# A two-layer transformer with experts on one core: wider score maxima, and the second attention in two interleaved passes over resident rows

## The chip, the core and the metric

The kernel runs on one core of a Trainium2 chip. The metric is the time of one execution on the device in microseconds (us); the time of a kernel is the median of its runs.

## The reference

8192 tokens (32 sequences of 256, width D = 128) go through two layers, each an attention and a feed-forward with 8 experts. The first attention takes its softmax over the sequences (axis 1 of `hbqk` is the batch): a maximum over 32 values for each pair of query and key. The second attention has a band mask in place of a softmax and a layer norm behind it. The first layer gives each token one expert, the second gives it two of 8 and a shared feed-forward of width 512.

```python
    x = L0_attn_x
    xn = _layernorm(x)
    x = x + attn0(xn) + ffn0(xn)      # 16 heads of 8; softmax over the batch; top-1 experts, relu
    xn = _layernorm(x)
    x = x + attn1(xn) + ffn1(xn)      # band mask, then layer norm; shared FFN + top-2 experts, silu
# attn0
    scores = jnp.einsum('bqhd,bkhd->hbqk', Q, K)
    attn = jax.nn.softmax(scores, axis=1)
    heads = jnp.einsum('hbqk,bkhd->bqhd', attn, V)
# attn1
    scores = jnp.einsum('bid,bjd->bij', q, k) / scale * band_mask
    out = _layer_norm(jnp.einsum('bij,bjd->bid', scores, v), ln_w, ln_b)
# ffn1
    top_k_gates, top_k_idx = jax.lax.top_k(xn @ gate_w.T, 2)
```

## The kernel before

The code is one function of stages, each a block with an instruction list for each engine and a barrier at its end. Engines meet through counting semaphores only: `wait_ge` on one engine, `then_inc` on the other. A tile is 512 tokens (NT = 16 tiles, four sub-tiles of 128 tokens each, NS = 64 sub-tiles in all).

**First attention** (105 to 811.6 us). 64 units, four for each of the 16 heads (two halves of the queries by two of the keys). A unit holds 128 x 128 x 32 scores. PE computes its scores twice. `s1_group` (L713) writes 8 sequences into one of two halves of the PSUM tile `pA`, and DVE takes their maxima (`group_max`, L818); four groups make a unit, and `unit_max` (L826) reduces the four results to the negated maximum `nm`. ACT and POOL split `nm` into two bf16 parts (L902, L946). `s2_group` (L725, L730) computes the scores again with the maximum subtracted into `pB`, four sequences at a time, and ACT takes the exponential (L920). DVE sums over the sequences in two halves (`half_sum`, L834) and takes the reciprocal (L840), POOL normalises (L961), and PE multiplies by the values (`pv_group`, L740). The order on DVE in a unit is maximum 0, half sum, maxima 1 to 3, `unit_max`, half sum, reciprocal. On PE one group of `s1` stands ahead of each pair of `s2` groups.

**Between** (811.6 to 1004.9 us): block tables and pad rows for the first layer's experts, and these experts.

**Stage d** (1004.9 to 1375 us): second attention, shared feed-forward and routing 1, tile by tile. SP loads three pieces a tile, two tiles ahead: L1335 the first attention's output, L1337 the experts' rows `d_ye`, L1339 the input `x`. For each tile:
- DVE: `first_sum` (L1477 adds `d_ye`, L1480 adds PE's projection, L98/L103 row statistics), `choose` (L1500 to L1509 with `first_of_largest`, L199 to L203, for each of the two choices), `norm` (L1489 tags, L1492), values (L1539), masks (L1544, L1548), `finish` of the tile before (L1521 to L1527), the shared output added (L1553), the attention output copied out of PSUM (L1557), `assign_rows` (L218 to L224), and the output's statistics (L98/L103). This is one list in program order, and the next tile's `first_sum` and `norm` stand in it between the steps of this tile.
- PE: projection (L1351) of the next tile, four `up` matmuls (L1375), queries and keys (L1388), values (L1395), scores (L1402), `down` (L1413), transpose (L1358) of the next tile, row counts (L212, L213), `attend` (L1422 to L1426), logits (L1366) of the next tile.
- ACT: `silu` (L1453), queries and keys out of PSUM (L1462), `copy_xT` (L1445) and a second copy of the normalised rows (L1447) with another tag.
- POOL: `inverse_deviation` (L109, L111) for the next tile, the 8 scatters of the tile before (L1579: each sends 128 rows to the places that routing chose), `inverse_deviation` for the output.

**Routing 1's block** (1375 to 1398.7 us): DVE makes the tables of blocks (L532 to L569), POOL scatters the pad rows (L524, 8 of them). Then the experts of layer 1 (1398.7 to 1682.1 us) and the last sum (1682.1 to 1726.2 us) follow.

Of the kernel before, what the change touches and what calls it, by code (L numbers as in the profile page):

```python
# [4 lines left out]
F32 = mybir.dt.float32  # L5
# [101 lines left out]
def inverse_deviation(pool, mv, rstd, eps, mhalf, added, count):  # L107

    pool.tensor_tensor(rstd, mv[:, :, 1], eps[:], ALU.add).then_inc(added, 1)  # L109
    pool.wait_ge(added, count + 1)  # L110
    return pool.tensor_tensor(rstd, rstd, mhalf[:], ALU.pow)  # L111


def layer_kernel(nc, x, Wq, bq, Wk, bk, Wv, bv, Wo, bo, gate0_w, gate0_b, w1_0, b1_0, w2_0, b2_0,
# [23 lines left out]
    with ctx:  # L138
# [22 lines left out]
        mhalf = sb("mhalf", [P, SUB])  # L161
        below = sb("below", [P, P])
        ones = sb("ones", [P, P])
        thr = sb("thr", [P, E, NS * TOPK])
        blk = sb("blk", [P, NB1, E])
        row0 = sb("row0", [P, NS], U32)
        dest0 = sb("dest0", [P, NS], U32)
        dest1 = sb("dest1", [P, TOPK, NS], U32)
# [11 lines left out]

        class Routing:
            pass

        def routing_tiles(pre, stack, top):
            r = Routing()
            r.lg = sb(pre + "_lg", [P, SUB, E], F32, stack)
            r.oh = [sb(f"{pre}_oh{i}", [P, SUB, E], F32, stack) for i in range(top)]
            r.hit = sb(pre + "_hit", [P, SUB, E], F32, stack) if top > 1 else r.oh[0]
            r.lg2 = sb(pre + "_lg2", [P, SUB, E], F32, stack) if top > 1 else None
            r.m = [sb(f"{pre}_m{i}", [P, SUB], F32, stack) for i in range(top)]  # L190
            r.c = [sb(f"{pre}_c{i}", [P, SUB], F32, stack) for i in range(top)]
            r.rowf = sb(pre + "_rowf", [P, SUB], F32, stack)
            r.rk = sb(pre + "_rk", [P, SUB, E], F32, stack)
            r.pick = sb(pre + "_pick", [P, SUB, E], F32, stack)
            return r

        def first_of_largest(dve, link, lg, oh, m, c, n):

            link(dve.tensor_reduce(m, lg[:], AX.X, ALU.max))  # L199
            link(dve.tensor_tensor(oh[:], lg[:], m.unsqueeze(2).broadcast_to([P, n, E]), ALU.is_equal))  # L200
            link(dve.tensor_tensor(oh[:], oh[:], prio[:].unsqueeze(1).broadcast_to([P, n, E]), ALU.mult))
            link(dve.tensor_reduce(c[:], oh[:], AX.X, ALU.max))
            link(dve.tensor_tensor(oh[:], oh[:], c[:].unsqueeze(2).broadcast_to([P, n, E]), ALU.is_equal))  # L203

        def count_rows(pe, hit_done, counted, routed, links, t, rt, pG):


            pe.wait_ge(hit_done, t + 1)
            if started(t, 1):
                pe.wait_ge(routed, links * t)  # L210
            hit = rt.hit[:].rearrange("p n e -> p (n e)")
            nc.tensor.matmul(pG[:, 0, 0, :], below[:], hit, start=True, stop=True)  # L212
            nc.tensor.matmul(pG[:, 1, 0, :], ones[:], hit, start=True, stop=True).then_inc(counted, 1)  # L213

        def assign_rows(dve, link, rt, pG, free, rows):

            for j in range(SUB):
                link(dve.tensor_copy(rt.rk[:, j, :], free[:]))  # L218
                link(dve.tensor_tensor(free[:], free[:], pG[:, 1, 0, j * E:(j + 1) * E], ALU.add))
            link(dve.tensor_tensor(rt.rk[:], rt.rk[:], pG[:, 0, 0, :].rearrange("p (n e) -> p n e", e=E), ALU.add))  # L220
            for oh, row in zip(rt.oh, rows):
                link(dve.tensor_tensor(rt.pick[:], oh[:], rt.rk[:], ALU.mult))
                link(dve.tensor_reduce(rt.rowf[:], rt.pick[:], AX.X, ALU.add))
                link(dve.tensor_copy(row, rt.rowf[:]))  # L224
# [10 lines left out]
        with ExitStack() as ph:  # L235
# [7 lines left out]
            zero = sb("zero", [P, SUB], F32, ph)  # L243
# [66 lines left out]
            def _(pool):  # L310
# [44 lines left out]
                pool.iota(thr[:], [[0, E], [P, NS * TOPK]], base=0, channel_multiplier=0,  # L355
                          allow_small_or_imprecise_dtypes=True)
                pool.iota(blk[:], [[1, NB1], [0, E]], base=0, channel_multiplier=0,
                          allow_small_or_imprecise_dtypes=True)
                for i in range(TOPK):
                    pool.iota(dest1[:, i, :], [[TOPK, NS]], base=i, channel_multiplier=TOPK * NS)  # L360
# [133 lines left out]
        def blocks(pre, calls, free, start, xs, eb, bs, nb, ph):  # L494
# [7 lines left out]
            need = sb(pre + "need", [P, E, NS * TOPK], F32, ph)  # L502
            nblk = sb(pre + "nblk", [P, E], F32, ph)
            end = [sb(f"{pre}end{i}", [P, E], F32, ph) for i in range(2)]
            past = sb(pre + "past", [P, nb, E], F32, ph)
            mine = sb(pre + "mine", [P, nb, E], F32, ph)
            first = sb(pre + "first", [P, nb, E], F32, ph)
# [5 lines left out]
            def pad_steps(pool):  # L513
# [7 lines left out]
                               fill[:, E:E + SPARE, :]).then_inc(r_dma, 16)  # L521
                pool.wait_ge(r_pad, calls + 1)
# [6 lines left out]
            def table_steps(dve):  # L529
                link = chain(dve, r_link, calls * BLOCK_LINKS)  # L530
                dve.wait_ge(r_lane, calls + 1)
                link(dve.tensor_scalar(padf[:], free[:], lanes[:], None, ALU.add))  # L532
                dve.tensor_copy(pad[:], padf[:]).then_inc(r_pad, 1)

                link(dve.tensor_tensor(cnt[:], free[:], region[:], ALU.subtract))
                link(dve.tensor_tensor(need[:], cnt[:].unsqueeze(2).broadcast_to([P, E, NS * TOPK]),
                                       thr[:], ALU.is_gt))
                link(dve.tensor_reduce(nblk[:], need[:], AX.X, ALU.add))
                link(dve.tensor_copy(end[0][:], nblk[:]))
                cur, step = 0, 1  # L540
                while step < E:
                    a, b = end[cur], end[1 - cur]
                    dve.tensor_copy(b[:, 0:step], a[:, 0:step])
                    link(dve.tensor_tensor(b[:, step:], a[:, step:], a[:, 0:E - step], ALU.add))
                    cur, step = 1 - cur, 2 * step
                last = end[cur]

                link(dve.tensor_tensor(past[:], blk[:, 0:nb, :],
                                       last[:].unsqueeze(1).broadcast_to([P, nb, E]), ALU.is_ge))
                link(dve.tensor_reduce(ebf[:], past[:], AX.X, ALU.add))  # L550
                dve.memset(eb[:, nb:], 0)
                link(dve.tensor_scalar(eb[:, 0:nb], ebf[:], float(E - 1), None, ALU.min))
                dve.tensor_scalar(mine[:, :, 0:1], past[:, :, 0:1], -1.0, 1.0, ALU.mult, ALU.add)
                link(dve.tensor_tensor(mine[:, :, 1:E], past[:, :, 0:E - 1], past[:, :, 1:E], ALU.subtract))

                link(dve.tensor_tensor(nblk[:], last[:], nblk[:], ALU.subtract))
                link(dve.tensor_tensor(first[:], blk[:, 0:nb, :],
                                       nblk[:].unsqueeze(1).broadcast_to([P, nb, E]), ALU.subtract))
                link(dve.tensor_scalar(first[:], first[:], float(P), None, ALU.mult))
                link(dve.tensor_tensor(first[:], first[:], region[:].unsqueeze(1).broadcast_to([P, nb, E]),  # L560
                                       ALU.add))
                link(dve.tensor_tensor(first[:], first[:], mine[:], ALU.mult))
                link(dve.tensor_reduce(bsf[:], first[:], AX.X, ALU.add))

                link(dve.tensor_tensor(ebf[:], blk[:, 0:nb, 0], last[:, E - 1:E].broadcast_to([P, nb]),
                                       ALU.subtract))
                link(dve.tensor_scalar(ebf[:], ebf[:], float(P), float(E * REG), ALU.mult, ALU.add))
                link(dve.tensor_tensor(ebf[:], ebf[:], past[:, :, E - 1], ALU.mult))
                link(dve.tensor_tensor(bs[:], bsf[:], ebf[:], ALU.add))  # L569
            return pad_steps, table_steps  # L570


# [3 lines left out]
        with ExitStack() as ph:  # L576
            qk = sb("qk", [KROWS, 2, 2, T], BF16, ph)

            GM = 2 * BG
# [29 lines left out]
            b_rt = sem("b_rt")  # L609
# [1123 lines left out]
```

## Time and profile before

| | us |
|---|---|
| median of 3 runs | 1731.65 (1730.65 to 1733.9) |
| profiled execution | 1728.17 |
| its span | 1726.2 |

Around the span of the profiled execution lie 2.0 us. In the span PE is busy for 1422.5 us (82%), DVE for 1242.7 (72%), POOL for 1031.5 (60%), ACT for 886.4 (51%). A busy share over the whole span says little here, since the limit changes from stage to stage: a stage is read from the busy times of its own stretch, from the list of one period in it, and from what ended the idle time ahead of an instruction (in brackets, "<-" and the releaser).

### The profile page before, as it was taken

Reading aid. Unit: us, or ns where it says so; the run is one execution under the profiler, and the core shown is the slowest. Engines: PE = TensorE matmul, PEld = TensorE weight load, DVE = VectorE, ACT = ScalarE, POOL = GpSimd, SP = SyncE. Lnnn points to the kernel's source line nnn. Section 1 sums busy time; section 2 is a strip of 40 time slices with the busy share of each in tenths; the row PEclk is TensorE's granted clock in tenths of the full one; section 3 lists DMA queues with packets and bytes.
Section 4 is the critical chain, followed back from the end, with each engine's and each line's share of the span. In section 5 each row is a group of like instructions: output and inputs, shape, how many; then the busy total and the mean of one; then the engine's idle time right before and its main releaser. Section 6 shows DMA issues by size and latency. Waiting matters only on the chain. (4 is left out here: it accounts for less than half of the span.)

```text
span 1726.2 us, 41972 instructions
## 1 busy us (share of the span) xinstructions
PE 1422.5 (82%) x14758; PEld 1101.9 (64%) x14759; DVE 1242.7 (72%) x2603; ACT 886.4 (51%) x1437; POOL 1031.5 (60%) x746
## 2 busy tenths in 40 slices
PE   7868999999999999995399948888888359999970
PEld 5545666666666666663399936666666259999970
DVE  5569999999999999994465637777777553333328
ACT  7728888888888888883144412222222124444430
POOL 7626888888888888888344414455454444444440
PEclk9959999999999999997699969888988679999995
DMA  7962333333333333211633221111110022222218
GB/s 229 304 177 78 82 82 82 82 81 81 81 81 81 81 84 86 74 26 23 200 89 102 72 80 61 63 61 61 64 62 25 25 61 67 64 67 67 63 53 292
DMA packets 113329, 155.19 MB, mean 90 GB/s; under 512 B 18080, under 2 KB 84896, under 8 KB 108576
## 3 DMA queue, kind: packets, MB, share of 16 engines
q1 hardware_dynamic: 88352, 115.03, 23.9%
q0 software_dynamic: 13600, 28.45, 5.0%
q10 hardware_dynamic: 11232, 9.73, 1.7%
q8 instruction: 96, 1.57, 0.4%
q14 instruction: 49, 0.40, 0.1%
HBM read 95.33 MB, written 57.82 MB: 89 GB/s over the span
## 5 line engine op out<-in xcount | busy, mean ns | idle before, releaser
L920 ACT ACTIVATE Ex<-pB 128x512 f32<-128x512 f32 x512 | 515.0, 1082 | 83.9 <-PE pB L730 78.8
L961 POOL TENSOR_TENSOR V<-Ex,R 128x4096 f32<-128x4096 f32 x64 | 474.4, 7413 | 98.3 <-DVE R L840 98.3
L818 DVE TENSOR_REDUCE mg<-pA 128x128 f32<-128x1024 f32 x256 | 297.5, 1204 | 3.7 <-PE pA L713 3.4
L834 DVE TENSOR_REDUCE Z<-Ex 128x64 f32<-128x2048 f32 x128 | 290.7, 2273 | 4.6 <-ACT Ex L920 4.5
L730 PEld LDWEIGHTS pB<-qk 72*128 72x128 bf16 x2048 | 157.8, 97 | 122.4 <-issue 1.1
L725 PE MATMUL pB<-mh,identb 128*128 128x512 bf16 x512 | 196.7, 384 | 36.2 <-ACT Ex L920 34.9
L1112 POOL DMA_INDIRECT y_d<-x1yb,x1xb x136 | 130.4, 959 | 152.0 <-DVE x1yb L1227 78.0
L730 PE MATMUL pB<-qk 72*128 72x128 bf16 x2048 | 199.0, 219 | 0.0
L725 PE MATMUL pB<-ml,identb 128*128 128x512 bf16 x512 | 194.0, 379 | 0.0
L740 PE MATMUL pO<-V,Vh 128*8 128x128 f32 x4096 | 161.2, 278 | 12.7 <-POOL V L961 12.7
L713 PE MATMUL pA<-qk 72*128 72x128 bf16 x2048 | 162.4, 224 | 8.6 <-DVE mg L818 4.9
L713 PEld LDWEIGHTS pA<-qk 72*128 72x128 bf16 x2048 | 118.6, 99 | 66.1 <-DVE mg L818 33.7
L1227 DVE COPY x1yb<-x1pY 128x128 f32<-128x128 f32 x136 | 39.7, 292 | 160.6 <-issue 82.6
L1579 POOL DMA_INDIRECT xs_d<-d_xn,d_idx x128 | 127.3, 995 | 38.1 <-issue 38.1
L1135 PE MATMUL x1pU<-x1xT,x1w1s 128*128 128x128 f32 x1088 | 145.9, 277 | 0.0
L1146 PE MATMUL x1pY<-w2T,x1hT 128*128 x1088 | 143.8, 275 | 1.6 <-ACT x1hT L1184 1.6
L1135 PEld LDWEIGHTS x1pU<-x1xT,x1w1s 128*128 128x128 f32 x1088 | 133.3, 193 | 0.9
L1146 PEld LDWEIGHTS x1pY<-w2T,x1hT 128*128 128x128 f32 x1088 | 132.4, 192 | 1.9 <-issue 1.8
L1184 ACT ACTIVATE x1hT<-x1pU 128x512 f32<-128x512 f32 x136 | 81.3, 598 | 90.1 <-PE x1pU L1135 80.2
L1112 POOL DMA_INDIRECT y_d<-x0yb,x0xb x72 | 69.0, 959 | 87.1 <-DVE x0yb L1224 45.8
L740 PEld LDWEIGHTS pO<-V,Vh 128*8 128x8 f32 x4096 | 88.0, 90 | 40.8 <-POOL V L961 13.8
L109 POOL TENSOR_TENSOR d_rs<-d_mv,eps 128x4 f32<-128x4 f32 x32 | 11.3, 352 | 165.3 <-DVE d_mv L103 165.3
(232 smaller groups left out, 2446.2 us busy)
## 6 DMA issues: line engine op xcount, KB each, us to landing
qk<-qs_d SPq DMA_DIRECT2D x96, 192.0 KB
qk<-ks_d SPq DMA_DIRECT2D x96, 192.0 KB
x1xb<-xs_d SPq DMA_DIRECT2D x136, 64.5 KB
f_ye<-y_d SPq DMA_DIRECT2D x16, 512.0 KB, 4.0
qs_d<-parts SPq DMA_DIRECT2D x16, 384.0 KB, 3.0
ks_d<-parts SPq DMA_DIRECT2D x16, 384.0 KB, 3.1
x0xb<-xs_d SPq DMA_DIRECT2D x72, 64.5 KB
xn_d<-xn SPq DMA_DIRECT2D x16, 258.0 KB, 3.3
```

The source lines that it names most:

```text
L713: ins = nc.tensor.matmul(pA[:, g % 2, c, :], qk[:, s, 1, kc * HT + tok:kc * HT + tok + P], qk[:, s, 0, qh * HT + tok:qh * HT + tok + P], s ...
L725: nc.tensor.matmul(pB[:, g % 2, :, :], identb[:], m[:, j, :].unsqueeze(1).broadcast_to([P, BG, P]), start=(i == 0), stop=False, skip_group ...
L730: ins = nc.tensor.matmul(pB[:, g % 2, c, :], qk[:, s, 1, kc * HT + tok:kc * HT + tok + P], qk[:, s, 0, qh * HT + tok:qh * HT + tok + P], s ...
L740: ins = nc.tensor.matmul(pO[32 * c:32 * c + DK, g, :], Vh[:, s, kc * B + BG * g + c, :], En[:, j % 2, BG * g + c, :], start=(kc == 0 and g ...
L818: dve.tensor_reduce(mg[:, :, g], pA[:, g % 2, :, :].rearrange("p b q -> p q b"), AX.X, ALU.max).then_inc(b_red, 1)
L834: dve.tensor_reduce(Z[:, q], Ex[:, j, q, :], AX.X, ALU.add).then_inc(b_sum, 1)
L920: act.activation(Ex[:, j, :, BG * g:BG * (g + 1)].rearrange("p q b -> p b q"), pB[:, g % 2, :, :], ACT.Exp).then_inc(b_exp, 1)
L961: pool.tensor_tensor(En[:, j % 2, :, :].rearrange("p b q -> p q b"), Ex[:, j, :, :], R[:, j % 2, :].unsqueeze(2).broadcast_to([P, P, B]), ...
L1112: pool.indirect_dma_start(out=y, out_offset=bass.IndirectOffsetOnAxis(xb[:, q, D:DR].bitcast(U32), 0), in_=yb[:, q, :], in_offset=None).th ...
L1135: ins = nc.tensor.matmul(pU[q % 2][:, c // 2, c % 2 * P:(c % 2 + 1) * P], w1s[:, q % 4, c * P:(c + 1) * P], xT[:, q % 2, :], start=True, s ...
L1146: ins = nc.tensor.matmul(pY[q % 2][:].unsqueeze(1), hT[:, q % 2, c, :], w2L[:, bass.ds(e, 1), c, :], start=(c == 0), stop=(c == HC - 1))
L1579: pool.indirect_dma_start(out=xs1_d, out_offset=bass.IndirectOffsetOnAxis(idx[:, q, i, j:j + 1], 0), in_=xn[:, q, i, j, :], in_offset=None ...
```

## The change

**First attention.** A group of `s1` has 16 sequences in place of 8, so a unit has two maxima of 2048 elements a partition in place of four of 1024, and `unit_max` reduces two results in place of four. `pA` is one buffer of four banks; before, it was two of two banks. `s1_group` waits for the maximum just before it, no longer for the one before that. On PE a group of 16 matmuls stands ahead of the first and of the fifth `s2` group. On DVE: maximum 0, half sum, maximum 1, `unit_max`, half sum, reciprocal.

**Stage d** becomes 80 slices, five for each tile. The first pass (projection, sums, norm, transpose, logits) takes a tile a slice and ends with slice 15; the second pass of tile k (queries, keys, values; up; scores; down; attend) lies in slices 5k to 5k + 4. The transposed rows of all tiles stay in the space of the first layer's expert weights, the normalised rows in `xn`; loads run four tiles ahead. POOL adds `d_ye`. ACT normalises, both the rows and the attention's output, the latter straight out of PSUM, with a shift that POOL works out. The copies L1447 and L1557 and the DVE steps L1492 and L1521 go. Between the scatters of the first and of the second choice POOL rewrites the tags, behind a wait for the scatters.

**Routing 1** is done in two batches of 32 sub-tiles, whose DVE steps are spread over slices 8 to 24. The 128 scatters follow in slices 16 to 79, two a slice. The pad rows come at the end of stage d, the tables in slices 31, 36 and 41, and the block of its own goes. The tables' constants `thr` and `blk` are broadcast.

```diff
-            GM = 2 * BG
+            GM = 4 * BG
-            pA = pb("pA", [P, 2, GM, P], ph)
+            pA = pb("pA", [P, GM, P], ph)
                 def s1_group(n, s, qh, kc, g):
-                    if not isinstance(n, int) or n >= 2:
-                        pe.wait_ge(b_red, n - 1)
+                    if not isinstance(n, int) or n >= 1:
+                        pe.wait_ge(b_red, n)
                         for g in range(0, NBG, 2):
-                            s1(g // 2)
+                            if g % (NBG // NM) == 0:
+                                s1(g // (NBG // NM))
                         if more:
                             group_max(u + 2, 1)
-                            group_max(u + 2, 2)
-                            group_max(u + 2, 3)
                             unit_max(u + 2, (j + 2) % 4)
...
             @block.tensor
+                for i in range(SLICES * NT):
+                    k, p = i // SLICES, i % SLICES
+                    if i < NT:
+                        if i + 3 < NT:
+                            project(i + 3)
+                        transpose(i)
+                    if p == 0:
+                        queries_keys(k)
+                        values(k)
+                    elif p < 3:
+                        up(k, 2 * p - 2)
+                        up(k, 2 * p - 1)
+                    elif p == 3:
+                        scores(k)
+                        if k in ROUTE_AT:
+                            count_hits(k, ROUTE_AT.index(k))
+                        down(k, 0)
+                    else:
+                        if k in ROUTE_AT:
+                            count_prior(ROUTE_AT.index(k))
+                        down(k, 1)
+                        attend(k)
+                    if i < NT:
+                        logits(i)
...
             @block.vector
+                for i in range(SLICES * NT):
+                    k, p = i // SLICES, i % SLICES
+                    if i + 3 < NT:
+                        first_sum(i + 3)
+                    if p == 0:
+                        if k >= 1:
+                            out_statistics(k - 1)
+                        take_values(k)
+                    elif p == 3:
+                        mask(k)
...
+                    elif p == 4:
...
+                        if k >= 1:
+                            finish(k - 1)
+                        add_shared(k)
...
             @block.gpsimd
+                for i in range(SLICES * NT):
+                    k, p = i // SLICES, i % SLICES
+                    if i + 4 < NT:
+                        add_experts(i + 4)
+                    if i + 3 < NT:
+                        deviation(i + 3)
+                    if p == 1 and k >= 1:
+                        out_deviation(k - 1)
+                    if i == NT - 4:
+                        pad_fill(pool)
+                    if i >= 16:
+                        for m in range(2 * (i - 16), 2 * (i - 16) + 2):
+                            scatter(m)
+                out_deviation(NT - 1)
+                pad_rows(pool)
```

`out_statistics(k)` waits for `attend(k)`, and `out_deviation(k)` for `out_statistics(k)`; `add_shared(k)` waits for `down(k)`, `values(k)` and `take_values(k)` write and read the PSUM tile `pV` that `down` shares; `norm_out(k)` on ACT waits for `out_deviation(k)`, stands behind the last `silu` of tile k + 1, and `attend(k + 1)` waits for it.

## Rows read from the trace of the kernel before

**Rows 1.** Stretches by stage: engines' busy us (instructions), PE clock granted, DMA share, GB/s.
```profile
105.00:811.60 706.60, 649.02 (x9210) 423.74 (x9214) 675.97 (x519) 552.26 (x655) 567.20 (x192) 0.98 0.31 79
1004.90:1375.00 370.10, 291.41 (x1600) 225.50 (x1600) 263.65 (x1104) 79.17 (x129) 171.84 (x192) 0.84 0.18 58
1375.00:1398.70 23.70, 0.00 (x0) 0.00 (x0) 16.96 (x28) 0.00 (x0) 13.19 (x12) 0.50 0.15 47
```
**Rows 2.** Timeline, DVE, one unit of the first attention: start, us, engine, line, form.
```profile
406.43 1.16 DVE L818 TENSOR_REDUCE mg<-pA 128x128 f32<-128x1024 f32 x1
407.51 2.27 DVE L834 TENSOR_REDUCE Z<-Ex 128x64 f32<-128x2048 f32 x1
...
413.20 0.69 DVE L826 TENSOR_REDUCE nm<-mg 128x128 f32<-128x512 f32 x1
...
416.99 1.16 DVE L818 TENSOR_REDUCE mg<-pA 128x128 f32<-128x1024 f32 x1
```
**Rows 3.** Groups by line: busy us, mean ns, idle us ahead of them and its releaser.
```profile
L818 DVE TENSOR_REDUCE mg<-pA 128x128 f32<-128x1024 f32 x256 | 297.5, 1204 | 3.7 <-PE pA L713 3.4
```
**Rows 4.** Timeline, first attention: the first four maxima and `s1` groups.
```profile
111.49 4.71 DVE L818 TENSOR_REDUCE mg<-pA 128x128 f32<-128x1024 f32 x4
112.77 2.16 PE L713 MATMUL pA<-qk 72*128 72x128 bf16 x16 [1.84 <-DVE mg L818]
```
**Rows 5.** Timeline, DVE, stage d: the first load's end, and one step of two successive tiles.
```profile
1011.02 0.69 DVE L1477 TENSOR_TENSOR x<-x,d_ye 128x512 f32<-128x512 f32 x1 [15.60 <-DMA x<-in_L_attn_x_dram]
...
1230.89 0.69 DVE L1557 COPY d_o<-d_pM 128x512 f32<-128x512 f32 x1 [3.05 <-remote]
...
1251.95 0.69 DVE L1557 COPY d_o<-d_pM 128x512 f32<-128x512 f32 x1 [3.10 <-remote]
```
**Rows 6.** Timeline, PE, stage d at full clock: f32 matmuls (two records each).
```profile
1236.51 1.88 PE L1375 MATMUL d_pH<-d_xnT,w1T 128*128 128x512 f32 x4
1238.23 1.05 PE L1395 MATMUL d_pV<-wqkv,d_xnT 128*128 128x128 f32 x8
1239.12 1.50 PE L1402 MATMUL d_pM<-d_qkT 128*128 128x128 f32 x12
```
**Rows 7.** POOL's scatters by source: durations in ns, minimum/median/maximum, first and last start.
```profile
L1579 POOL DMA_INDIRECT xs_d<-d_xn,d_idx x128: 955/962/1404, 1047.3 to 1374.0; - x128
```
**Rows 8.** Groups by line, POOL, as in rows 3.
```profile
L961 POOL TENSOR_TENSOR V<-Ex,R 128x4096 f32<-128x4096 f32 x64 | 474.4, 7413 | 98.3 <-DVE R L840 98.3
L524 POOL DMA_INDIRECT xs_d<-r1fill,r1pad x8 | 10.2, 1274 | 2.4 <-issue 2.4
L111 POOL TENSOR_TENSOR d_rs<-d_rs,mhalf 128x4 f32<-128x4 f32 x32 | 33.2, 1038 | 2.5
L109 POOL TENSOR_TENSOR d_rs<-d_mv,eps 128x4 f32<-128x4 f32 x32 | 11.3, 352 | 165.3 <-DVE d_mv L103 165.3
```
**Rows 9.** Timeline, stage d, tile 0 (no scatters yet), then tile 5, POOL's scatters among them.
```profile
1035.40 0.60 PE L1358 MATMUL d_pC<-ident,d_xn 128*128 128x128 f32 x4
1036.04 0.59 ACT L1445 COPY d_xnT<-d_pC 128x512 f32<-128x512 f32 x1 [5.64 <-PE d_pC L1358]
...
1132.59 1.03 POOL L1579 DMA_INDIRECT xs_d<-d_xn,d_idx  x1 [0.18 <-issue]
...
1138.10 0.60 PE L1358 MATMUL d_pC<-ident,d_xn 128*128 128x128 f32 x4
...
1141.59 0.96 POOL L1579 DMA_INDIRECT xs_d<-d_xn,d_idx  x1 [0.30 <-issue]
...
1144.05 0.69 DVE L1553 TENSOR_TENSOR x<-d_pY,x 128x512 f32<-128x512 f32 x1 [3.60 <-remote]
1144.11 0.59 ACT L1445 COPY d_xnT<-d_pC 128x512 f32<-128x512 f32 x1 [11.01 <-remote]
```
**Rows 10.** Waits, 1060 to 1370 us: who waited for what, us in total, times, longest.
```profile
ACT d_xnT L1445 <- remote: 138.3, 13, 12.3
```
**Rows 11.** Stretch after the wait of rows 9, columns as in rows 1.
```profile
1147.00:1150.00 3.00, 3.00 (x10) 1.97 (x10) 2.62 (x16) 0.00 (x0) 0.14 (x1) 0.50 0.00 0
```

More of the change, by code:

```diff
@@ L179, in layer_kernel @@
         V = sb("V", [P, H, NS, DK], F32, vstack)
[L181 to L224, printed above, removed]
@@ L527, in pad_steps, with table_parts @@
                 pool.wait_ge(r_dma, 16 * (E + 1) * (calls + 1))
-            def table_steps(dve):
+            def table_parts(dve):
                 link = chain(dve, r_link, calls * BLOCK_LINKS)
[L531 to L569, printed above, removed]
@@ L1028, in _ @@
             def _(dve):
-                table_steps(dve)
+                for part in table_parts(dve):
+                    part()
                 dve.wait_ge(c_s, 16 * SMALL)
@@ L1468, in _, with norm, copy_xT @@
-                copy_xT(0, 0)
-                sweep(NT, body, 4)
+                def norm(t):
+                    q = t % 4
+                    act.wait_ge(d_rs, t + 1)
+                    for j in range(SUB):
+                        ins = act.activation(xn[:, t * SUB + j, 0:D], rows_of(t)[:, j, :], ACT.Identity,
+                                             bias=shift[:, q, j:j + 1], scale=rs[:, q, j:j + 1])
+                    ins.then_inc(d_xn, 1)
+                def copy_xT(t):
+                    act.wait_ge(d_tr, t + 1)
+                    act.copy(xnT_of(t), pX[:].rearrange("p j n -> p (j n)")).then_inc(d_xT, 1)
@@ new lines, in norm_out @@
+                def norm_out(k):
+                    s = k % 2
+                    act.wait_ge(d_rs2, k + 1)
+                    if k >= 2:
+                        act.wait_ge(d_acc, k - 1)
+                    for j in range(SUB):
+                        ins = act.activation(o[:, s, j, :], pO[:, j, :], ACT.Identity,
+                                             bias=shift2[:, s, j:j + 1], scale=rs2[:, s, j:j + 1])
+                    ins.then_inc(d_on, 1)
+                norm(0)
+                norm(1)
@@ new lines, in _ @@
+                for i in range(SLICES * NT):
+                    k, p = i // SLICES, i % SLICES
+                    if i < NT:
+                        copy_xT(i)
+                    if p == 0:
+                        if k >= 1:
+                            act.wait_ge(d_s, 2 * k)
+                        for n in range(2):
+                            act.wait_ge(d_qk, 2 * k + n + 1)
+                            act.activation(qkT[:, n, :], pM[:, n, :], ACT.Identity,
+                                           bias=bqk1[:, n:n + 1]).then_inc(d_qks, 1)
+                    elif p < 3:
+                        silu(k, 2 * p - 2)
+                        silu(k, 2 * p - 1)
+                        if p == 2 and k >= 1:
+                            norm_out(k - 1)
+                    if i + 2 < NT:
+                        norm(i + 2)
+                    if i < NT:
+                        copy_logits(i)
```

579 lines of the change are left out of this document (333 added, 246 removed).

## The prediction

> **What bounds the kernel now.** I read first the busy times by stage, then one period of the engine that is busiest in a stage, then what ended its idle time.
>
> In the first attention DVE is busy for 675.97 of 706.60 us and PE for 649.02 [rows 1]. One unit takes 416.99 − 406.43 = 10.56 us [rows 2], and no row there carries idle time; ahead of all 256 maxima together DVE idled 3.7 us [rows 3]. So DVE's list sets this stage, and PE is near behind.
>
> In stage d no engine is full: PE 291.41, DVE 263.65, POOL 171.84 of 370.10 us [rows 1]. The period there is 1251.95 − 1230.89 = 21.06 us a tile, of which DVE waits 3.10 us in one place, with the releaser "remote" [rows 5]: by the profile no engine had anything left to do. The timelines of two tiles show what that is [rows 9]. In tile 0, without scatters, ACT's copy starts 1036.04, right after PE's transposes. In tile 5 the transposes end at 1138.10 + 0.60 = 1138.70, the copy starts at 1144.11: 5.4 us late. In between, POOL's 8 scatters run back to back from 1132.59, one each (1141.59 − 1132.59)/7 = 1.29 us, and the last ends at 1142.55; DVE's L1553, which waits for PE too, starts at 1144.05. PE's signals came about 1.5 us after the run of scatters ended. The waits view counts this 13 times [rows 10]. I call it **the hold**. Behind it PE is left cold: it was granted half its clock (0.50) from 1147 to 1150 [rows 11], the lower of its two levels, 1.2 GHz.
>
> Routing 1's block is 23.70 us with nothing on PE [rows 1].
>
> **The change, part by part.**
>
> *Wider maxima.* Four maxima of 1024 elements (1.16 each) become two of 2048, the size of a half sum, 2.27 [rows 2]: 4.64 → 4.54 by durations, about 0.20 less by starts, since an overlap at each end counts too. `unit_max` halves: from 2.27 us for 2048 elements and 0.69 for 512 an element costs 1.58/1536 = 1.03 ns, so 256 fewer save 0.26. Together 0.36 to 0.46 a unit; I take 0.43, nearer the starts, as DVE is gapless: 62 units × 0.43 = 26.7 us. Against it: in the first two units there is nothing to cover the new alternation. Four maxima with their matmuls overlapped took 4.71 us; 16 matmuls alone took 2.16 us there [rows 4], so four serial pairs lose some 4 us. Later the 16 matmuls (half of 2.16 at full clock, 1.1 us) must lie under the half sum between two maxima, 2.27 us, and under the rest of the unit, about 3.5 us: cover with 1.2 and 2.4 us to spare. Net **−23** us (bounds −18 and −28).
>
> *Routing 1's block goes.* Its DVE work, 16.96 us, moves under POOL and PE work of the second pass. Pads stay at the end: 8 × (1.27 + 0.30) ≈ 10.5 to 12.6 us by the pads of this block [rows 8], or by the scatters of 0.96 [rows 7] 10.2; I take 10.5, as nothing on DVE runs beside them any more, and 3.2 us to the experts' first load.
>
> *First pass.* Loads land at 1011.0 [rows 5]; then one chain (POOL's add 0.9, projection 1 to 2, sum and statistics 2.2, deviation 2.1, four norms 1.7, transposes and signals), with each step's start of a cold engine about 13 us, an estimate between their sum, 9, and twice that; nothing covers it: slice 0 on PE near 1024.5. A 512-column matmul costs 0.86 us (1238.23 − 1236.51 over two), four of 128 columns 0.89 [rows 6]. A slice has 12 of 128 columns' size (projection, transposes at half price, logits: 2.2 us) and a fifth of the second pass, which is 6 × 0.86 + (4 + 6 + 16 + 6) × 0.22 = 12.2 us: 4.67 us a slice, 75 in 16. On top I put 4 for the cold clock, 8 for `norm_out` standing ahead of `copy_xT` on ACT, 3 for routing's DVE steps. POOL's part of a slice, an add (512 × 7.41/4096 = 0.93 us) and a deviation (1.04 + 3 × 0.35 = 2.1 [rows 8]), fits beside. The scatters begin near **1110**.
>
> *Second pass with the scatters.* Without other limits POOL is the bound: 10 scatters a tile × 1.27 = 12.7, and `out_deviation` 2.1 ahead of them. DVE had 21.06 − 3.10 = 18.0 us of work a tile [rows 5]; what the second pass keeps is seven steps of a tile's 512 elements at 0.69 [rows 5] and the statistics, about 1.5: 6.3 us. ACT was busy for 79 us in the whole stage [rows 1] and gains two norms a tile. Neither is a limit.
>
> But scatters stand back to back in the new order as well, longer runs than before, 10 for 8. `out_deviation(k−1)` waits for `out_statistics`, which waits for PE's `attend` and stands on DVE behind `add_shared`, which waits for `down`. Both PE signals fall into the run, at some 6 to 7.5 us from its start, as `down` and the transposes did in tile 5. If held, a tile is one serial loop: 10 scatters 12.7, release 1.45, `add_shared` 0.69, statistics 1.5, deviation 2.0 = **18.35 us**. The PE work (12.2 us, part of it at half clock) fits into the loop. The rewritten tags add two waits, 4 us. So 12.8 tiles × 18.35 + 4 = 239; stage d's last scatter ends near 1349. Then release, sum, statistics, deviation 5.5, pads 10.5, and 3.2: the experts begin near 1368, where they did at 1398.7: **−31** us.
>
> The removed second copy (ACT) and output copy (L1557) are off the path: at nothing.
>
> *A rule against it.* The pads of routing 1's block, beside DVE's tables, took 1274 ns in the mean, against 962 for the median of the scatters [rows 7, 8]. The Trainium skill, "SBUF — State Buffer", section "Who interferes with whom", says that a DVE instruction in a mode using both of its port pairs locks GpSimd out, descriptors included. By that rule scatters beside tables would cost as the pads do. In rows: 0.31 more for at most the 128 scatters, +40 us, if DVE's work beside them were all of that sort. The median of 128 scatters, beside 18 us of DVE work a tile, is 962, so I charge nothing and widen the range.
>
> **The sum.** The profiled execution took 1728.17 us: 1728.2 − 23 − 31 = 1674. The median of the runs is 3.5 above the profiled execution, so **1678**.
>
> **Rivals.**
>
> *No hold.* Nothing but the order of before makes signals late; then POOL's list is the bound: 12.8 × (12.7 + 2.1) + 4 = 194, the scatters end near 1304, the experts begin at 1320: −79, total **1630**. For it: tile 0's copy came at once. Against: 13 late copies. The same page and section of the Trainium skill say that PE and ACT never wait on anyone; by that rule this is the outcome. The trace disagrees, with 5.4 us in tile 5.
>
> *A deeper hold.* If PE comes cold out of each wait, its `scores` fall late into the run and are held too; then the masks and `attend` follow only after release: two masks 1.4, `attend` 6 × 0.22 = 1.3, and 0.3 for signals, 21.4 us a tile, +39, **1717**; with `up` held as well up to 24 us, 1750. For it: the half clock [rows 11]. Against: at full clock `scores` come some 2 us into the run, and the delay grew to 5.4 us only over a whole run; tile 5's scatters began 5.5 us ahead of the transposes [rows 9].
>
> *Slower: one score buffer.* If PE comes to the next `s1` group later than the spare 1.2 us, DVE waits for 16 matmuls at every maximum: up to 2 × 0.92 us in each of 62 units, +114, with the gain of 0.43 kept: 1678 + 114 = **1792**; it is slower than before from 0.95 us a unit on. For it: PE is busy 649 of 706 us and stands behind ACT in the same list; two buffers hid this. Against: the half sum is twice as long as the group.
>
> *The first attention gains nothing* (waits take what the maxima gave): 1701.
>
> **Chances.** Forecast 0.45; no hold 0.22; deeper hold 0.17 (a quarter of it no faster than before); slower by the score buffer 0.10; no gain in the first attention 0.06. The range goes from the no-hold case's lower side, 1620 (the scatters' start may be 10 us earlier), to 1722, past the deeper hold's first step. It leaves out part of no hold, the far end of the deeper hold and the slower case: about 2 in 10. A measurement tells some 0.2% (3.5 us) from no change. Faster 0.84, within it 0.04, slower 0.12.
>
> **What would show it.** Right: DVE's unit in the first attention at 10.1 us with no idle ahead of L818's successor; in stage d a period of about 18 us, POOL idle some 5.5 us a tile ahead of `out_deviation`, and DVE's `add_shared` starting 1.5 us after the last scatter of each run. No hold: a period near 15 us and POOL without idle. Deeper hold: the masks, too, start after the run. Score buffer: idle ahead of the maxima, released by PE. The forecast is wrong if the scatters start much later than 1110, which would be the first pass's serial chain, or if their duration is 1.2 us and not 0.96.

## The result, and the profile after

The median went from 1731.9 to 1672.87 us (8 runs each), a ratio of 0.9659 with a 95% interval of 0.9643 to 0.9675. The forecast was 1678. The sum came out; its two terms did not. One execution among all the runs below, 4003.93 us with the memset of 600 elements in the kernel before, was a slow one and is left out of that ratio.

The first fence is of the kernel before: the first attention's last instruction on DVE, stage d's first load on SP and the first load of layer 1's experts. The second has the same three places of the kernel after (its line numbers are lower), with its first maximum ahead.

```profile
796.13 0.95 DVE L840 RECIPROCAL R<-Z 128x128 f32<-128x128 f32 x1
...
1004.91 0.63 SPq L1335 DMA_DIRECT2D d_oT<-oT_d  x1
...
1398.75 0.35 SPq L1099 DMA_DIRECT2D x1xb<-xs_d  x1
```
```profile
110.44 2.28 DVE L771 TENSOR_REDUCE mg<-pA 128x128 f32<-128x2048 f32 x1
...
786.17 0.95 DVE L793 RECIPROCAL R<-Z 128x128 f32<-128x128 f32 x1
...
994.54 0.63 SPq L1315 DMA_DIRECT2D d_room<-oT_d  x1
...
1336.67 0.35 SPq L1053 DMA_DIRECT2D x1xb<-xs_d  x1
```

From these the profiled executions divide as follows (the one after took 1666.56 us, 6 below the median); the first maximum of before stands in [rows 4].

| | before | after | measured | forecast |
|---|---|---|---|---|
| first attention, first maximum to last reciprocal | 684.6 | 675.7 | −8.9 | −23 |
| stage d and routing 1's block, to the experts' first load | 393.8 | 342.1 | −51.7 | −31 |
| all else | 647.8 | 647.0 | −0.8 | 0 |
| span | 1726.2 | 1664.8 | −61.4 | −54 |

**First attention after.** The timeline of DVE through one early unit (half sum, second maximum, and the next unit's half sum) and through one later unit, each with PE's 16 `s1` matmuls for the second maximum; then the group of the maxima (busy, mean ns, idle ahead and its releaser). They answer to [rows 2, 3].

```profile
149.78 2.27 DVE L787 TENSOR_REDUCE Z<-Ex 128x64 f32<-128x2048 f32 x1
149.92 1.07 PE L665 MATMUL pA<-qk 72*128 72x128 bf16 x16 [0.23 <-DVE mg L771]
151.97 2.28 DVE L771 TENSOR_REDUCE mg<-pA 128x128 f32<-128x2048 f32 x1
...
159.94 2.27 DVE L787 TENSOR_REDUCE Z<-Ex 128x64 f32<-128x2048 f32 x1
...
404.42 2.23 DVE L771 TENSOR_REDUCE mg<-pA 128x128 f32<-128x2048 f32 x1
406.56 2.27 DVE L787 TENSOR_REDUCE Z<-Ex 128x64 f32<-128x2048 f32 x1
407.77 1.07 PE L665 MATMUL pA<-qk 72*128 72x128 bf16 x16
408.87 2.29 DVE L771 TENSOR_REDUCE mg<-pA 128x128 f32<-128x2048 f32 x1
411.20 0.42 DVE L779 TENSOR_REDUCE nm<-mg 128x128 f32<-128x256 f32 x1
411.54 2.28 DVE L787 TENSOR_REDUCE Z<-Ex 128x64 f32<-128x2048 f32 x1
...
414.72 2.23 DVE L771 TENSOR_REDUCE mg<-pA 128x128 f32<-128x2048 f32 x1
```
```profile
L771 DVE TENSOR_REDUCE mg<-pA 128x128 f32<-128x2048 f32 x128 | 289.4, 2261 | 14.7 <-PE pA L665 11.9
```

The early unit takes 159.94 − 149.78 = 10.16 us, 0.40 less than before; the later one 414.72 − 404.42 = 10.30, 0.26 less. Its rows carry no idle time, but the second maximum no longer overlaps the half sum ahead of it: it starts at 408.87, 0.03 us after PE's matmuls end at 408.84. In the early unit they ended at 150.99, 0.98 ahead of it. The 11.9 us that the group lists as waits for PE are apart from this: they all lie in the first units, as here.

```profile
114.71 2.29 DVE L771 TENSOR_REDUCE mg<-pA 128x128 f32<-128x2048 f32 x1 [1.98 <-PE pA L665]
```

**Stage d after.** POOL's timeline at the end of the first run of scatters, and then at the change from one run to the next, five tiles on. L1666 is the first of the four steps of `out_deviation`.

```profile
1121.77 0.96 POOL L1693 DMA_INDIRECT xs_d<-d_xn,d_idx  x1 [0.30 <-issue]
1127.54 0.20 POOL L1666 TENSOR_TENSOR d_rs<-d_mv,eps 128x4 f32<-128x4 f32 x1 [4.82 <-DVE d_mv L103]
...
1214.48 0.96 POOL L1693 DMA_INDIRECT xs_d<-d_xn,d_idx  x1 [0.30 <-issue]
1215.46 0.21 POOL L1666 TENSOR_TENSOR d_rs<-d_mv,eps 128x4 f32<-128x4 f32 x1
...
1230.05 0.21 POOL L1666 TENSOR_TENSOR d_rs<-d_mv,eps 128x4 f32<-128x4 f32 x1
```

The first run ends at 1122.73 and POOL then waits 4.82 us for DVE's statistics: the loop that the forecast put into every tile. At 1215.46 the deviation follows the last scatter at once, and the period is 1230.05 − 1215.46 = 14.59 us: POOL's list and nothing else. POOL's waits from 1108 to 1321 (who waited for what, us in total, times, longest) say how often the loop ruled (the second row is the rewritten tags):

```profile
POOL d_rs L1666 <- DVE d_mv L103: 13.5, 3, 8.5
POOL d_xn L1676 <- DMA xs_d<-d_xn,d_idx: 3.1, 2, 1.7
```

Three waits for DVE in 13 tiles, 13.5 us. The forecast's loop has 1.45 + 0.69 + 1.5 = 3.6 us in each. The other full tiles took 14.6 to 17.6 us.

### The profile page after: what moved, and what is told of

It reads as the page before. It is cut to its first block and busy times, and to the rows that moved or that the text cites. A ratio compares the mean times of both kernels' runs of the same rounds, so it can differ in the third digit from the quotient of the medians.

```text
span 1664.8 us, 41351 instructions
## 1 busy us (share of the span) xinstructions
PE 1409.8 (85%) x14738; PEld 1083.7 (65%) x14739; DVE 1097.9 (66%) x1833; ACT 924.5 (56%) x1565; POOL 1063.1 (64%) x827
## 5 line engine op out<-in xcount | busy, mean ns | idle before, releaser
L871 ACT ACTIVATE Ex<-pB 128x512 f32<-128x512 f32 x512 | 524.2, 1104 | 108.7 <-PE pB L682 105.5
L912 POOL TENSOR_TENSOR V<-Ex,R 128x4096 f32<-128x4096 f32 x64 | 480.1, 7502 | 76.0 <-DVE R L793 75.9
L771 DVE TENSOR_REDUCE mg<-pA 128x128 f32<-128x2048 f32 x128 | 289.4, 2261 | 14.7 <-PE pA L665 11.9
L665 PE MATMUL pA<-qk 72*128 72x128 bf16 x2048 | 140.6, 223 | 10.9 <-DVE mg L771 10.9
L677 PEld LDWEIGHTS pB<-mh,identb 128*128 128x128 bf16 x512 | 49.5, 97 | 70.4 <-ACT Ex L871 69.0
```

Source lines behind the costliest of these rows:

```text
L665: ins = nc.tensor.matmul(pA[:, c, :], qk[:, s, 1, kc * HT + tok:kc * HT + tok + P], qk[:, s, 0, qh * HT + tok:qh * HT + tok + P], start=Tr ...
L677: nc.tensor.matmul(pB[:, g % 2, :, :], identb[:], m[:, j, :].unsqueeze(1).broadcast_to([P, BG, P]), start=(i == 0), stop=False, skip_group ...
L771: dve.tensor_reduce(mg[:, :, g], pA[:].rearrange("p b q -> p q b"), AX.X, ALU.max).then_inc(b_red, 1)
L871: act.activation(Ex[:, j, :, BG * g:BG * (g + 1)].rearrange("p q b -> p b q"), pB[:, g % 2, :, :], ACT.Exp).then_inc(b_exp, 1)
L912: pool.tensor_tensor(En[:, j % 2, :, :].rearrange("p b q -> p q b"), Ex[:, j, :, :], R[:, j % 2, :].unsqueeze(2).broadcast_to([P, P, B]), ...
```

## The experiments

All ratios are to the kernel before, measured beside each; the changed kernel's is 0.9659 (0.9643 to 0.9675). Nothing was left out of any kernel.

**Each part alone.** `attn_only` is the kernel before with the first attention's part of the diff (GM, `pA`, the wait, the order); `stage_only` is the changed kernel with that part undone:

```diff
-            GM = 4 * BG
+            GM = 2 * BG
...
-            pA = pb("pA", [P, GM, P], ph)
+            pA = pb("pA", [P, 2, GM, P], ph)
...
-                        pe.wait_ge(b_red, n)
+                        pe.wait_ge(b_red, n - 1)
...
```

> The kernel before with the first attention's part of the change alone: 16 sequences a group, one score buffer. Theory (from the trace of the changed kernel: the unit goes from 10.56 to 10.30 us, and the eight maxima of the first units wait for PE): 62 x 0.26 = 16 us won, some 8 lost at the start, so -8 to -10 us, ratio 0.994 to 0.995, stage d as before. Rival (the forecast's size): 10.13 us a unit and 4 us lost, -23 us, ratio 0.987. Rival (one buffer costs as much as the wider maximum gives): 0, ratio 1.000.

> The changed kernel with the first attention as it was before (8 sequences a group, two buffers). Theory: the two parts are independent, so about -50 us against the kernel before, ratio 0.971, with stage d's part as in the changed kernel. Rival (the forecast's split, stage d worth 31 us): -31 us, ratio 0.982. Rival (stage d's gain depends on when the first attention ends): neither.

`attn_only`: 0.992 (0.9898 to 0.9942), −13 us (−10 to −18). `stage_only`: 0.9717 (0.9698 to 0.9737), −49 us. Together 62, against 59 for the whole: the parts add up, and the forecast's split, 23 and 31, is refuted on both sides. In `attn_only`'s trace stage d's first load stands at 996.5, 8.4 us earlier than before, nearer to the −8.9 of the table than to the median's 13. Why the profiles show some 9 and the medians 13 is open.

**Is there a hold, and is it the scatters?** In the kernel before a POOL memset was put behind each scatter, of 4, 300 and 600 elements. It does nothing but take time on POOL.

```diff
                                 in_=xn[:, q, i, j, :], in_offset=None).then_inc(d_sc[q], 16)
+                            pool.wait_ge(d_gap, 8 * t + 4 * i + j + 1)
+                            pool.memset(gap[:], 0.0).then_inc(d_gap, 1)
...
```

> The kernel before, with one POOL memset of 4 elements behind each scatter of stage d (128 in all); nothing is left out. Theory (PE's signals are held while POOL issues scatters back to back, and another POOL instruction between them lets the signals pass): the tile of stage d goes from 21.06 us to DVE's 18 us, about -45 us, ratio 0.974, although POOL has 0.2 to 0.3 us more work for each scatter. Rival (the wait is not made by the scatters, or is made by scatters at any spacing): each run of 8 scatters is 2 us longer, +0 to +30 us, ratio 1.00 to 1.017, and ACT's copy still starts about 1.5 us after the run.

> As the one with the memset of 4 elements, with a memset of 600 elements (about 0.6 us) behind each scatter. Theory (held signals pass in the gaps): POOL's list is then 8 x 1.95 + 4 = 19.5 us a tile and becomes the limit, below the 21.06 of before: -15 to -25 us, ratio 0.986 to 0.991. Rival (scatters at any spacing hold the signals to the run's end): the run is 5.3 us longer, so the tile is 26 us, +75 us, ratio 1.043.

> The kernel before, with a POOL memset of 300 elements behind each scatter of stage d; nothing is left out. The memset of 4 elements left the scatters 1.27 us apart and gained nothing; that of 600 put them 1.75 us apart and gained 34 us. Here they should be some 1.45 us apart. Theory (what counts is the distance between scatters, and it works by degrees): between the two, -10 to -30 us, ratio 0.983 to 0.994. Rival (there is a step, and it lies above this distance): +0 to +20 us, ratio 1.00 to 1.012. Rival (the step lies below): POOL has 0.3 us a scatter less than with 600, so -34 us or more, ratio 0.980 or less.

| behind each scatter | from scatter to scatter | ratio |
|---|---|---|
| nothing (before) | 1.27 us | 1 |
| memset of 4 | 1.27 us | 1.0026 (1.0015 to 1.0036) |
| memset of 300 | 1.50 us | 0.9723 (0.9708 to 0.9738) |
| memset of 600 | 1.74 us | 0.9804 (0.9785 to 0.9823) |

(The spacing for 600 is read from the same edit in the changed kernel, below.) The memset of 4 vanishes in the 0.30 us that stand between two scatters anyway, so the spacing stays, and so does the wait. The memset of 300 adds 47 us of work to POOL, by its mean of 0.37, and takes 48 us off the kernel. First the waits of ACT, 1060 to 1370 us, with the memset of 4; then, 1060 to 1330 us, with that of 300:

```profile
ACT d_xnT L1447 <- remote: 147.6, 14, 11.7
```
```profile
ACT d_xnT L1447 <- issue: 39.5, 7, 5.6
ACT d_xnT L1447 <- PE d_pC L1360: 36.5, 6, 6.4
```

The same copy, L1445 in [rows 10], which came late 13 times before, now starts within 0.8 us of the end of PE's transposes in every tile: here is one tile with the memset of 300, POOL's scatters still running, between DVE's copies out of PSUM of two successive tiles.

```profile
1186.76 0.68 DVE L1559 COPY d_o<-d_pM 128x512 f32<-128x512 f32 x1
...
1200.19 0.60 PE L1360 MATMUL d_pC<-ident,d_xn 128*128 128x128 f32 x4
...
1200.83 0.58 ACT L1447 COPY d_xnT<-d_pC 128x512 f32<-128x512 f32 x1 [5.64 <-issue]
1201.13 0.97 POOL L1581 DMA_INDIRECT xs_d<-d_xn,d_idx  x1 [0.17 <-issue]
...
1205.25 0.68 DVE L1559 COPY d_o<-d_pM 128x512 f32<-128x512 f32 x1
```

The transposes end at 1200.79 and the copy starts at 1200.83. The tile is 18.49 us, DVE's 18.0 with no wait to speak of; before it was 21.06 [rows 5]. So the hold is real, it comes from scatters 1.27 us apart, and at 1.50 it is gone. My step theory of "another instruction between them" fell with the memset of 4: it is the distance that counts. The memset of 600 gains 14 us less than that of 300; POOL's longer list can account for it, but no trace here shows it.

**What limits the second pass of the changed kernel?** The same memsets there, and two edits of `out_deviation`; first 600 elements behind all scatters.

> The changed kernel with a memset of 600 elements behind each of the 128 scatters, which puts them 1.75 in place of 1.27 us apart; nothing is left out. Theory (POOL's list is the limit of the second pass in the changed kernel, and held signals cost only the first two runs of scatters): 128 x 0.49 = 62 us more on POOL, up to 13 won back, so +48 to +62 against the changed kernel, ratio to before 0.994 to 1.002. Rival (the forecast's loop, in which held signals set every tile): the gap frees the signals as it did in the kernel before, so 17.5 + 2.1 = 19.6 in place of 18.35 us a tile, +16, ratio 0.975.

0.9868 (0.9852 to 0.9885), 36 us more than the changed kernel: what gained 34 us before loses as much here. Three successive powers on POOL in this kernel, and two scatters:

```profile
1229.62 1.04 POOL L1670 TENSOR_TENSOR d_rs<-d_rs,mhalf 128x4 f32<-128x4 f32 x1
...
1235.09 0.96 POOL L1695 DMA_INDIRECT xs_d<-d_xn,d_idx  x1 [0.17 <-issue]
1236.83 0.96 POOL L1695 DMA_INDIRECT xs_d<-d_xn,d_idx  x1 [0.17 <-issue]
...
1249.11 1.04 POOL L1670 TENSOR_TENSOR d_rs<-d_rs,mhalf 128x4 f32<-128x4 f32 x1
1268.59 1.04 POOL L1670 TENSOR_TENSOR d_rs<-d_rs,mhalf 128x4 f32<-128x4 f32 x1
```

19.49 us a tile, twice the same: 10 × 1.74 + 2.06 = 19.46, POOL's list to the tenth. POOL's extra work, 128 × 0.47 = 60, exceeds the loss by 24 us; the signals that come in time now are what can have paid for that.

```diff
+                    if m < 20:
+                        if m >= 1:
+                            pool.wait_ge(d_gap, m)
+                        pool.memset(gap, 0.0).then_inc(d_gap, 1)
```

> The changed kernel with the memset of 600 elements behind the first 20 scatters only, the two runs in which DVE's add_shared and the ranks of routing's second batch came late. Theory (held signals cost these two tiles some 5 and 8 us): -13 for the signals, +10 for POOL, so -3 us against the changed kernel, ratio 0.964, and POOL no longer waits for DVE behind either run. Rival (the two tiles were long for another reason, the second batch's DVE steps): +10 us, ratio 0.972.

> The changed kernel with the memset of 150 elements behind the first 20 scatters only; nothing left out. With it behind all scatters the two tiles that took 19.9 and 23.0 us took 16.5 and 18.4, and the later ones 16.2 and more in place of 14.6. Theory (held signals are dear only where routing's second batch and the first two runs meet, and the small gap frees them): -8 us against the changed kernel, ratio 0.9613. Rival (what is won in these two tiles is lost in the next, since POOL's list or the loop behind it catches up with the same end): 0 to -2 us, ratio 0.965.

> The changed kernel with a memset of 150 elements behind each scatter, which should put them some 1.38 us apart; nothing left out. Theory (at this distance PE's signals pass, and POOL's list is the limit): every tile then takes 10 x 1.38 + 2.06 = 15.9 us where the changed kernel took 14.6 to 23.0, 16.3 in the mean: 0 to -6 us against it, ratio 0.9625 to 0.966. Rival (at this distance the signals are still held): POOL's work adds 128 x 0.11 = 14 us, ratio 0.974.

With the 600 behind the first 20: 0.9635 (0.9617 to 0.9654). With 150 behind the first 20: 0.9657 (0.9638 to 0.9676). With 150 behind all: 0.9689 (0.9672 to 0.9707). None is clearly better than 0.9659. In the second's trace the first two tiles are 1 to 2 us shorter, a later one is 20.0 us long, and six more behind it take 17 to 18; the time won at one place came back at another. In the first's trace POOL no longer waits behind either of the first two runs, as expected, but of the later tiles four take 18 us; it is read further in the next section. The forecast for 150 behind all was half right: the steady tile is 16.2 us, POOL's list with 1.37 us a scatter, but some tiles stay at 17 to 19, and the time is no better.

`after_short_dev` lets POOL do only the power; DVE adds eps ahead of it and makes the shift behind it:

```diff
+                    dve.tensor_tensor(rs2[:, k % 2, :], mv2[:, k % 2, :, 1], eps[:], ALU.add).then_inc(d_agg2, 1)
...
                 def out_deviation(k):
                     pool.wait_ge(d_agg2, k + 1)
+                    pool.tensor_tensor(rs2[:, k % 2, :], rs2[:, k % 2, :], mhalf[:], ALU.pow).then_inc(d_ve2, 1)
```

> The changed kernel with the output's deviation on POOL cut to the power alone; DVE adds eps ahead of it and works out the shift behind it, in the third slice of the tile. Theory (POOL's list is the limit): 2.06 - 1.2 = 0.85 us less for each of 13 tiles, -11 us against the changed kernel, ratio 0.9595. Rival (the loop through DVE and PE is the limit): no gain, or some us slower, as DVE's list now waits for POOL, ratio 0.966 to 0.970.

0.9667 (0.9639 to 0.9694): no gain, so the rival. POOL's waits for DVE in this kernel, 1108 to 1330 us, one of them 18.0 us ahead of the first run, and POOL's start at one change of runs:

```profile
POOL d_rs L1680 <- DVE d_rs L1547: 48.8, 8, 18.0
```
```profile
1252.05 1.04 POOL L1680 TENSOR_TENSOR d_rs<-d_rs,mhalf 128x4 f32<-128x4 f32 x1 [3.85 <-DVE d_rs L1547]
```

30.8 us in 7 tiles against 13.5 in 3: the loop through PE and DVE stands in front more often. But the edit did more than shorten POOL's list by 0.85 us. DVE now makes the shift in the tile's third slice, so ACT's norm and PE's `attend` come later: in nine of 13 tiles `attend` ended 7 us or more after the first scatter of its run, in the changed kernel in four. So this run doesn't show how near the list and the loop are to each other in the changed kernel.

`after_split_dev` puts each of the four steps of `out_deviation` ahead of a scatter of its own, in place of all four ahead of the run:

```diff
                         for m in range(2 * (i - 16), 2 * (i - 16) + 2):
+                            if p in (1, 2):
+                                next(steps)
                             scatter(m)
```

> The changed kernel with the four steps of the output's deviation, which stand together ahead of each run of ten scatters, each put ahead of one of four successive scatters. POOL's work is the same. Theory (the changed kernel escapes the hold since `attend` waits for the norm of the tile before, and so falls into the first 3 us of a run; a norm that comes 4 us later puts attend and the statistics into the middle of the run, where signals are held): tiles of 17 to 19 us in place of 14.6, +20 to +50 us against the changed kernel, ratio 0.977 to 0.995. Rival (four breaks in the run let signals pass): the two long tiles and the stretches of 16 to 18 us go, -10 to -20 us, ratio 0.954 to 0.960.

0.9649 (0.9621 to 0.9678), as the changed kernel: neither forecast of the time came. The mechanism of the theory did: in every tile `attend` now ended 8 us or more after the first scatter of its run, and the statistics came up to 7.1 us after that. The waits of POOL for DVE, 1100 to 1335 us, 17.5 of them ahead of the first run, and DVE's statistics in a tile whose `attend` had ended at 1247.61:

```profile
POOL d_rs L1666 <- DVE d_mv L103: 42.2, 8, 17.5
```
```profile
1251.61 0.89 DVE L98 BATCH_NORM_STATS2 d_st<-d_pO 128x6 f32<-128x128 f32 x4 [3.57 <-remote]
```

Behind the first two runs POOL waited for DVE in six tiles, 11.4 us in all, in the changed kernel in one, 0.2 us. But POOL's list became shorter: a tile without a wait takes 14.2 us (power at 1157.13 and at 1171.33) in place of 14.6. The two work against each other, and the runs can't tell what is left.

**The cheap version.** The kernel before with the wider maxima and the memset of 300:

> The kernel before with the wider maxima and the memset of 300 elements behind each scatter; stage d otherwise as before, nothing left out. Theory (the two gains lie in different stages and add up: 0.992 and 0.9723): ratio 0.9643, 62 us, as much as the whole change, without the two passes. Rival (they overlap): ratio above 0.968.

0.9686 (0.9664 to 0.9707), −54 us. It is 7 us short of the sum that was expected, and the median lies just past where the rival begins. The traces show no overlap of that size: from its first load to the experts' first load stage d takes 351.9 us here and 350.4 with the memset of 300 alone, and the first attention 675.3, as in `attn_only` (675.2). So two small edits give 54 of the change's 59 us, with stage d otherwise as it was.

## Why the prediction was right, and where it was not

**The wider maxima, −23, measured −8.9 (−13 by the medians of `attn_only`).** The step that failed is "Later the 16 matmuls ... must lie under the half sum between two maxima, 2.27 us ...: cover with 1.2 and 2.4 us to spare". DVE's own list came out nearly as worked out: the seven units from 139.62 to 210.76 take 10.16 us each (10.13 forecast). But PE can't keep that pace: its matmuls for the second maximum start 0.14 us after the half sum's start in the units of 149.78 and 159.94, then some 0.2 us later from unit to unit, and 1.2 us after it from 221 on. Then the spare time is used up and the second maximum starts 0.03 to 0.04 us after they end. From there on units take 10.3 us, and PE, busy for 101.13 of 103.07 us from 303.49 to 406.56, sets the pace. That is the score-buffer rival, at some 0.13 us a unit in place of up to 1.84:

| | us |
|---|---|
| 62 units at 10.16 in place of 10.56 | −24.8 |
| 54 second maxima late by PE, measured from half sum to maximum against 2.19 | +7.1 |
| start of the stage | +8.6 |
| sum | −9.1 |

The start cost 8.6 us in place of 4: I counted four serial pairs, but seven maxima stand there before the first half sum, six of them behind a wait for PE. That sum comes 139.62 − 110.44 = 29.2 us after the first maximum, before 132.06 − 111.49 = 20.6.

**Stage d, −31, measured −51.7.** The step that failed is "as `down` and the transposes did in tile 5. If held, a tile is one serial loop ... 18.35 us", applied to every tile. The first runs went so: POOL waited 4.82 us behind the first run, and DVE's `add_shared` came 1.0 us after its last scatter:

```profile
1123.74 0.69 DVE L1556 TENSOR_TENSOR x<-d_pV,x 128x512 f32<-128x512 f32 x1 [5.64 <-remote]
```

Later ones did not: 14.6 us in four, within 0.2 of the rival without hold, and 15 to 18 in between. From the first scatter, 1110.23, to the end of the last, 1320.20, it took 210 us, between the 239 of the forecast and the 194 of the rival.

The place of PE's signals in the run was taken wrongly: "Both PE signals fall into the run, at some 6 to 7.5 us from its start". In the last nine tiles `attend` ended only 3.1 to 4.4 us after the first scatter, and DVE's statistics started at most 1.0 us after it. Where it ended 8.4 and 7.0 us after the first scatter, in the first and third run, they started 7.4 and 4.4 us after it. First a late tile of the changed kernel, then one of `after_gap_first`, whose scatters have no memset from the third run on: the first scatter of the run, the last matmuls of `attend`, `add_shared` (second fence only), the statistics, and POOL's next deviation.

```profile
1246.68 1.05 POOL L1693 DMA_INDIRECT xs_d<-d_xn,d_idx  x1 [0.16 <-issue]
1249.40 0.39 PE L1401 MATMUL d_pO<-d_v,d_sm 128*128 128x128 f32 x2
1250.76 0.88 DVE L98 BATCH_NORM_STATS2 d_st<-d_pO 128x6 f32<-128x128 f32 x4
...
1259.23 0.21 POOL L1666 TENSOR_TENSOR d_rs<-d_mv,eps 128x4 f32<-128x4 f32 x1
```
```profile
1230.75 1.04 POOL L1695 DMA_INDIRECT xs_d<-d_xn,d_idx  x1 [0.16 <-issue]
1235.62 0.39 PE L1403 MATMUL d_pO<-d_v,d_sm 128*128 128x128 f32 x2
1240.89 0.69 DVE L1558 TENSOR_TENSOR x<-d_pV,x 128x512 f32<-128x512 f32 x1 [6.08 <-remote]
1245.20 0.89 DVE L98 BATCH_NORM_STATS2 d_st<-d_pO 128x6 f32<-128x128 f32 x4 [3.62 <-remote]
1246.70 0.20 POOL L1668 TENSOR_TENSOR d_rs<-d_mv,eps 128x4 f32<-128x4 f32 x1 [3.47 <-DVE d_mv L103]
```

In the first, DVE's statistics are done at 1252.16 and wait 7 us for POOL: the list rules with room to spare. In the second, `attend` ends 2 us later in the run, the statistics start 9.2 us after it, and the tile takes 18.0 us, against 18.35 in the forecast. So the loop that was forecast exists, but tiles of the same code go either way, and in the changed kernel's profile most went the short way. What sends a tile one way or the other stays open. The place in the run is not the whole of it: in `after_gap_first` another `attend` ended 5.7 us into its run and its statistics started at once, and in the kernel before the copy came 4.3 to 6.7 us late in five tiles whose transposes ended only 4.2 to 4.7 us after the first scatter. Nor does the hold last just to the end of the run: in the kernel before, of 14 late copies ten started 1.1 to 1.6 us after the last scatter, two at its end and two 0.7 and 1.4 us ahead of it.

The other terms: the scatters began 115.7 us after the stage's first load, not 105. Of these 10.7 us, 4.5 are a slip of addition: 1024.5 + 75 + 4 + 8 + 3 is 1114.5, not 1110. The other 6 aren't separated by any run. The cold stretch for which 4 us were set down came; PE was granted 0.62 of its clock there (columns as in [rows 1]), which at most cost 10.95 × 0.38 = 4.2 us, an estimate from this row:

```profile
1088.00:1100.00 12.00, 10.95 (x66) 10.29 (x66) 1.81 (x6) 3.44 (x10) 2.18 (x3) 0.62 0.15 45
```

The end was 16.5 us from the last scatter to the experts' first load, forecast 19.2, since no release had to be waited for. 10.7 − 29 − 2.7 = −21: the difference to the forecast. That the predicted total was near is luck: the first attention's shortfall, 14 us, and this surplus of 21 nearly cancelled.

**The rule against it.** Scatters cost what I charged: their median is 962 ns as before [rows 7], though routing's tables now run beside them. Where the tables' operations on two inputs stand beside POOL, it does slow down (POOL, then DVE at the same time):

```profile
1198.57 1.24 POOL L1666 TENSOR_TENSOR d_rs<-d_mv,eps 128x4 f32<-128x4 f32 x1
1199.89 2.10 POOL L1668 TENSOR_TENSOR d_rs<-d_rs,mhalf 128x4 f32<-128x4 f32 x1
```
```profile
1198.46 1.29 DVE L511 TENSOR_TENSOR d_room<-d_room,region 128x1088 f32<-128x1088 f32 x1
1199.79 1.29 DVE L513 TENSOR_TENSOR d_room<-d_room 128x1088 f32<-128x1088 f32 x1
```

0.20 became 1.24 and 1.04 became 2.10: 2 us here, not the 40 in all. The Trainium skill, "SBUF — State Buffer", section "Who interferes with whom", says that a VectorE instruction with two inputs in SBUF contends with a GpSimd instruction that reads SBUF; the trace agrees. Its sentence that PE and ACT never wait on anyone stands there in a list on SBUF's ports, so "no hold" did not follow from it: PE itself did not wait in tile 5, but what waited for PE was served 5.4 us late [rows 9], and spacing the scatters took 48 us off.

## What to carry to other kernels

A wait whose releaser the profile calls "remote", while the named producer ended long ago, deserves a test of its own before a rewrite: here 300 elements of memset between scatters gave 48 of 59 us. When a forecast rests on a loop of several engines, work out where in the period each of its signals falls, and what the loop costs if one falls 2 us later: tiles of the same code took 14.6 us or 18.0. An engine that is just behind the limit becomes the limit as soon as the other's list shrinks; rows without idle time don't rule that out, so hold the start of a step against the end of what it waits for (408.84 and 408.87 above). And a buffer given up is paid at the start of the stage, where nothing covers it.

## What the runs showed of the hardware

Signals of PE to other engines came late while POOL issued indirect DMAs 1.27 us apart: 3.8 to 6.7 us in 14 of 16 tiles of the kernel before; with 1.50 us between them the same copy came at most 0.8 us after the transposes. At 1.37 us the hold was mostly gone: the row counts of routing's second batch reached DVE 1.0 us after PE's last matmul (1136.31 to 1137.28, memset of 150 behind all), in the changed kernel, at 1.27, 4.2 us after it (1138.85 to 1143.02). Another instruction between two scatters does not matter if the spacing stays: with the memset of 4 elements ACT's copy was late 14 times, 147.6 us in all. Not every signal is late: those of `attend` early in a run passed within 1.0 us. What in the chip holds them, and whether it is the number of signals or their time that counts, no run here settles.
